# Second attention, routing and FFN by halves of the tokens, the late half's attention between the early half's FFN units

### What does this kernel compute?

```python
# first FFN, end: every token gathers its 4 experts' rows and adds them, weighted
routed = sum(out_e[flat_e, pos] * gate)
x = x + shared + routed
# second attention, one head, no softmax; ctx gives keys and values (4 blocks of 512)
qp = relu(layernorm(x) @ Wq + bias_q)
logits = relu(qp @ kp.T) / sqrt(128) + mask
x = x + relu(logits @ vp)
# second FFN: 32 experts of width 64, all computed for all tokens, and a shared one
h = layernorm(x)
aff = sigmoid(h @ Wr + br)                       # 1024 x 32
top_v, top_i = top_k(aff, 8)
w_full[token, top_i] = top_v / (sum(top_v) + 1e-9)
shared = (silu(h @ Wg_s + bg_s) * (h @ Wu_s + bu_s)) @ Wd_s + bd_s
routed = sum over e of w_full[:, e] * ((silu(h @ Wg[e] + bg[e]) * (h @ Wu[e] + bu[e])) @ Wd[e] + bd[e])
x = x + shared + routed
```

### What was edited?

The order of the work behind the first FFN is rewritten. The tokens are split into an early half (blocks 0 and 1) and a late half (blocks 2 and 3). The early half goes through attention, routing and its 17 FFN units first; then the late half's 17 units follow, so that the units are ordered by half and not by expert pair. Block 2's and block 3's attention, second layernorm and routing are placed between the early half's units, at fixed unit numbers; their masks, and three of their layernorms, move from VectorE to GpSimd. A unit now has one PSUM bank each for gate, up and spread instead of two, and finer semaphores. Since every weight is used twice, far apart, all 16 pairs' weights are loaded into the 16-slot ring of the first FFN while its last 16 experts run, and the hardware loops over units are unrolled.

The diff, cut to its core (lines with + of rewritten functions, the removed lines where they are short):

```diff
...
-            for e in range(NE - RING, NE - XRING):
+            def load_pair(j):
+                dst = f_w[j]
+                sp.dma_start(dst[:, 0, :, :], A["L1_ffn_Wg"][2 * j:2 * j + 2].rearrange("e d i -> d e i")) \
+                    .then_inc(w_slot[j], 16)
+                sp.dma_start(dst[:, 1, :, :], A["L1_ffn_Wu"][2 * j:2 * j + 2].rearrange("e d i -> d e i")) \
+                    .then_inc(w_slot[j], 16)
+                sp.dma_start(f_wd[j], A["L1_ffn_Wd"][2 * j:2 * j + 2].rearrange("e i d -> (e i) d")) \
+                    .then_inc(w_slot[j], 16)
+            for e in range(NE - RING, NE):
                 sp.wait_ge(y_filled, e + 1)
-                load_slots(e + XRING, e % XRING)
+                if e < NE - XRING:
+                    load_slots(e + XRING, e % XRING)
                 store_y(e, e)
-            for e in range(NE - XRING, NE):
-                store_y(e, e)
-            def load_pair(j, r):
-                dst = f_w[r]
-                sp.dma_start(dst[:, 0, :, :], A["L1_ffn_Wg"][bass.ds(2 * j, 2)].rearrange("e d i -> d e i")) \
-                    .then_inc(f_slot[r], 16)
-                sp.dma_start(dst[:, 1, :, :], A["L1_ffn_Wu"][bass.ds(2 * j, 2)].rearrange("e d i -> d e i")) \
-                    .then_inc(f_slot[r], 16)
-                sp.dma_start(f_wd[r], A["L1_ffn_Wd"][bass.ds(2 * j, 2)].rearrange("e i d -> (e i) d")) \
-                    .then_inc(f_slot[r], 16)
-            for r in range(4):
-                load_pair(r, r)
-            with sp.Fori(0, PR // 4 - 1) as q:
-                j0 = 4 * q
-                for r in range(4):
-                    sp.wait_ge(f_acc, NHALF * (j0 + r + 2))
-                    load_pair(j0 + 4 + r, r)
+                load_pair(e - (NE - RING))
...
-            for r in range(NB + 3):
-                if r < NB:
-                    gather(QT * r)
-                if 0 <= r - 1 < NB:
-                    ln_pow(1, r - 1)
-                if r >= 3:
-                    ln_pow(2, r - 3)
-                if r < NB:
-                    gather(QT * r + 1)
+            def layernorm(k, b):
+                pool.wait_ge(ln_rstd[k], b + 1)
+                for i in range(QT * b, QT * (b + 1)):
+                    g.tensor_scalar(h_tok[:, i, :], x_tok[:, i, :], mv[:, i, 0:1], rstd[:, i:i + 1],
+                                    ALU.subtract, ALU.mult).then_inc(ln_norm[k], 1)
+            def add_mask(b):
+                for c in range(2):
+                    pool.wait_ge(s2_relu, 2 * b + c + 1)
+                    scaled = lg[b % 2][:, 2 * c:2 * c + 2, :]
+                    g.tensor_tensor(scaled, scaled, ff0T[:, 2 * c:2 * c + 2, :], ALU.add).then_inc(s2_masked, 1)
+            gather(0)
+            gather(1)
+            gather(2)
+            ln_pow(1, 0)
+            gather(3)
+            gather(4)
+            ln_pow(1, 1)
+            gather(5)
+            ln_pow(2, 0)
+            gather(6)
+            ln_pow(1, 2)
+            ln_pow(2, 1)
+            gather(7)
+            add_mask(2)
+            ln_pow(2, 2)
+            layernorm(2, 2)
+            ln_pow(1, 3)
+            layernorm(1, 3)
+            add_mask(3)
+            ln_pow(2, 3)
+            layernorm(2, 3)
...
+            def weigh1(b):
+                pe.wait_ge(s2_masked, 2 * b + 2)
+                if b:
+                    pe.wait_ge(logits_ready, b)
+                for qt in range(QT):
+                    for kt in range(CTB):
+                        last = t.matmul(PS[:, 7, qt * D:(qt + 1) * D], lg[b % 2][:, kt, qt * P:(qt + 1) * P],
+                                        vp[:, b * CTB + kt, :], start=(kt == 0), stop=(kt == CTB - 1))
+                last.then_inc(o2_filled, 1)
...
+            def turn_weights(h):
+                tiles = range(HALF * h, HALF * (h + 1))
+                pe.wait_ge(w_tok_ready, h + 1)
+                pe.wait_ge(qp_ready, QT * h + 2 + (1 - h))
+                for i in tiles:
+                    last = t.transpose(PS[0:E2 + 1, 4, (i % HALF) * P:(i % HALF + 1) * P], w_tok[:, i, :], ident[:, :])
+                last.then_inc(wT_filled, 1)
+                pe.wait_ge(split_ready, h + 1)
+                pe.wait_ge(s2_relu, 2 * (QT * h + 2 + (1 - h)))
+                split_ps = PS[:, 5, :].bitcast(bf16)
+                for i in tiles:
+                    last = t.transpose(split_ps[0:96, (i % HALF) * P:(i % HALF + 1) * P],
+                                       split[:, i, :, :].rearrange("p s e -> p (s e)"), ident_b[:, :])
+                last.then_inc(wT_filled, 1)
+            def up1(v):
+                h, u = divmod(v, UNITS)
+                cols = hT[:, h * 512:(h + 1) * 512]
+                if u == 0:
+                    rows, w_gate, w_up = I2, w_sh1[:, 0, :], w_sh1[:, 1, :]
+                    pe.wait_ge(ln_evac[2], 2 * h + 2)
+                else:
+                    rows = P
+                    w_gate, w_up = (f_w[u - 1][:, a, :, :].rearrange("d e i -> d (e i)") for a in range(2))
+                    pe.wait_ge(w_slot[u - 1], NE // RING * 48 + 48)
+                if v:
+                    pe.wait_ge(f_silu, v)
+                t.matmul(PS[0:rows, 0, :], w_gate, cols, start=True, stop=True).then_inc(f_filled, 1)
+                if u == 1:
+                    pe.wait_ge(f_h, v)
+                elif v:
+                    pe.wait_ge(f_gated, n_gated(v - 1))
+                t.matmul(PS[0:rows, 1, :], w_up, cols, start=True, stop=True).then_inc(f_filled, 1)
...
+            turn1(0)
+            queries1(0)
+            scores1(0)
+            turn1(1)
+            queries1(1)
+            weigh1(0)
+            scores1(1)
+            turn2(0)
+            route1(0)
+            weigh1(1)
+            turn2(1)
+            route1(1)
+            turn1(2)
+            queries1(2)
+            scores1(2)
+            for v in range(2 * UNITS):
+                up1(v)
+                if v:
+                    down1(v - 1)
+                if v == 0:
+                    turn_weights(0)
+                if v == 1:
+                    weigh1(2)
+                if v == 4:
+                    turn2(2)
+                    turn1(3)
+                if v == 5:
+                    route1(2)
+                    queries1(3)
+                if v == 6:
+                    scores1(3)
+                if v == 8:
+                    weigh1(3)
+                if v == 9:
+                    turn2(3)
+                if v == 10:
+                    route1(3)
+                if v == UNITS - 1:
+                    turn_weights(1)
+                if v % UNITS == 1:
+                    biases(v // UNITS)
+                if v % UNITS:
+                    spread(v)
+            down1(2 * UNITS - 1)
...
+            keep_hT(1, 0, PS[:, 4, 0:S])
+            keep_queries1(0)
+            relu_scores1(0)
+            keep_hT(1, 1, PS[:, 4, 0:S])
+            keep_queries1(1)
+            relu_scores1(1)
+            keep_hT(2, 0, PS[:, 7, S:2 * S])
+            keep_hT(2, 1, PS[:, 7, S:2 * S])
+            exp_logits(0)
+            keep_hT(1, 2, PS[:, 4, 0:S])
+            keep_queries1(2)
+            relu_scores1(2)
+            for v in range(2 * UNITS):
+                silu1(v)
+                if v == 0:
+                    keep_weights(0)
+                if v == 4:
+                    keep_hT(2, 2, PS[:, 7, S:2 * S])
+                    keep_hT(1, 3, PS[:, 4, 0:S])
+                if v == 5:
+                    keep_queries1(3)
+                if v == 6:
+                    relu_scores1(3)
+                if v == 9:
+                    keep_hT(2, 3, PS[:, 7, S:2 * S])
+                if v == 10:
+                    exp_logits(1)
+                if v == UNITS - 1:
+                    keep_weights(1)
...
+            def gated(v):
+                u = v % UNITS
+                rows = I2 if u == 0 else P
+                bias = vec[0:I2, 9:10] if u == 0 else vec[:, 9 + PR + u:10 + PR + u]
+                dve.wait_ge(f_filled, 2 * v + 2)
+                if v >= 2:
+                dst = f_t[v % 2] if u else f_hT[v % 2]
+                ins = v_.scalar_tensor_tensor(dst[0:rows, :], PS[0:rows, 1, :], bias, f_sg[v % 2][0:rows, :],
+                if u:
+                    dve.wait_ge(f_gated, n_gated(v))
+                    dve.wait_ge(f_spread, n_gated(v))
+                    v_.tensor_tensor(f_hT[v % 2][:, :], f_t[v % 2][:, :], PS[:, 2, :], ALU.mult).then_inc(f_h, 1)
+            def finish(h, q):
+                i = HALF * h + q
+                dve.wait_ge(f_acc, UNITS * (h + 1))
+                v_.tensor_tensor(h_tok[:, i, :], x_tok[:, i, :], PS[:, 3 + 3 * h, q * D:(q + 1) * D],
+            combine(0)
+            stats(1, 0)
+            layernorm(1, 0)
+            combine(1)
+            stats(1, 1)
+            add_mask(0)
+            layernorm(1, 1)
+            attended1(0)
+            stats(2, 0)
+            add_mask(1)
```

(300 more changed lines are left out.)

7 lines of the change are left out of this document (removed).

### Where does the old version spend its time?

The page is one execution under the profiler, slowest core; times in us unless marked ns, Lnnn a source line. Parts: engine busy times, 40 slices in busy tenths (PEclk is TensorE's granted clock), DMA queues, the critical chain, the costliest instruction groups (busy, mean ns, idle before and its releaser), DMA issues.

```text
span 817.2 us, 13619 instructions
## 1 busy us (share of the span) xinstructions
PE 687.5 (84%) x4935; PEld 509.1 (62%) x4935; DVE 480.8 (59%) x855; ACT 349.4 (43%) x667; POOL 376.0 (46%) x390
## 2 busy tenths in 40 slices
PE   2668999999999999999998972959995265799997
PEld 1546777777777777677775751649994154555554
DVE  5637778787787777877878467003332345434544
ACT  1236766757667566675675220203331111322221
POOL 4456675675766766667565163760002771000000
PEclk9969999999999999999999995759998578699999
DMA  8700000000000000000000041125753110001110
GB/s 269 227 1 2 2 1 1 2 1 2 2 1 2 1 1 2 1 1 2 1 2 1 1 128 34 39 75 167 219 144 81 48 42 1 0 20 30 39 29 26
DMA packets 55767, 33.61 MB, mean 41 GB/s; under 512 B 13825, under 2 KB 54264, under 8 KB 55578
## 3 DMA queue, kind: packets, MB, share of 16 engines
q1 hardware_dynamic: 51722, 28.53, 12.4%
q0 software_dynamic: 2048, 3.28, 1.4%
q10 hardware_dynamic: 1936, 0.99, 0.5%
HBM read 25.83 MB, written 7.86 MB: 41 GB/s over the span
## 4 chain that ended last, share of the span: by engine, by line
PE 59%; DVE 17%; POOL 9%; issue 6%; ACT 3%; DMA 3%; SPq 1%; POOLq 0%; DVEq 0%; ACTq 0%
PE PS L611 11%; PE PS L713 11%; PE PS L698 7%; DVE rcT L1373 6%; PE PS L972 4%; PE PS L959 3%; PE PS L962 3%; PE PS L869 3%; DVE negm L1365 3%; POOL oT L545 3%; POOL slots_in L535 3%; PE PS L691 3%; PE PS L879 2%; ACT shiftT L1130 2%; PE PS L646 2%
## 5 line engine op out<-in xcount | busy, mean ns | idle before, releaser
L611 PE MATMUL PS<-w_qkv,actT 128*128 128x128 f32 x896 | 128.7, 291 | 5.1 <-DVE actT L1320 2.9
L611 PEld LDWEIGHTS PS<-w_qkv,actT 128*128 128x128 f32 x896 | 110.8, 197 | 31.8 <-issue 23.7
L1365 DVE TENSOR_REDUCE negm<-PS 128x1 bf16<-128x768 f32 x128 | 114.3, 936 | 0.6 <-PE PS L663 0.6
L465 POOL TENSOR_TENSOR rk<-ssm,neg_half 128x8 f32<-128x8 f32 x64 | 106.2, 1659 | 5.3
L698 PE MATMUL PS<-kqT 64*128 64x256 f32 x768 | 99.5, 379 | 0.0
L713 PE MATMUL PS<-pT,v_cur 128*64 128x256 f32 x768 | 89.9, 383 | 0.6 <-issue 0.6
L1110 ACT ACTIVATE pT<-PS,mask_bias 128x512 f32<-128x512 f32 x128 | 80.7, 683 | 12.9 <-PE PS L698 12.9
L698 PEld LDWEIGHTS PS<-kqT 64*128 64x128 f32 x768 | 74.5, 190 | 7.6
L1112 ACT ACTIVATE pT<-PS 128x512 f32<-128x512 f32 x64 | 34.7, 595 | 97.5 <-PE PS L698 97.5
L463 POOL TENSOR_SCALAR ssm<-ss 128x8 f32<-128x8 f32 x64 | 16.2, 252 | 130.1 <-DVE ss L1355 127.4
L713 PEld LDWEIGHTS PS<-pT,v_cur 128*64 128x64 f32 x768 | 52.6, 137 | 33.5 <-issue 10.7
(11 more groups left out here) (229 smaller groups left out, 1226.0 us busy)
## 6 DMA issues: line engine op xcount, KB each, us to landing
slots_in<-zero_row SPq DMA_DIRECT2D x1, 2560.0 KB, 11.3
w_qkv<-slots_in SPq DMA_DIRECT2D x32, 80.0 KB, 2.3
slots_out<-actT SPq DMA_DIRECT2D x32, 80.0 KB, 2.1
w_g<-in_L_ffn_wg SPq DMA_DIRECT2D x16, 128.0 KB, 2.7
w_u<-in_L_ffn_wu SPq DMA_DIRECT2D x16, 128.0 KB, 2.9
oT<-in_L_ffn_wg SPq DMA_DIRECT2D x16, 128.0 KB, 2.4
oT<-in_L_ffn_wu SPq DMA_DIRECT2D x16, 128.0 KB, 2.4
pT<-in_L_ffn_wd SPq DMA_DIRECT2D x16, 128.0 KB, 2.9
```

Source lines behind the costliest of these rows:

```text
L465: link(g.tensor_tensor(rk[:, 8 * j:8 * j + 8], ssm[:, 8 * j:8 * j + 8], neg_half[:, 0:8], ALU.pow))
L611: last = t.matmul(PS[:, bank, i * P:(i + 1) * P], actT[:, m // HP, tile_i * P:(tile_i + 1) * P], w_qkv[:, a, cols], start=True, stop=True)
L1365: v_.tensor_reduce(negm[:, i, h:h + 1], PS[:, M_BANK + 2 * h:M_BANK + 2 * h + 2, 0:NKEY // 2], AX.XY, ALU.max, negate=True).then_inc(m_rea ...
```

### How fast was the old version?

| what | value |
|---|---|
| median of 3 runs | 818.39 us |
| profiled execution, its own time | 818.9 us |
| its span in the trace | 817.2 us |
| mean granted TensorE clock | 0.921 |
| busy: TensorE, VectorE, ScalarE, GpSimd | 687.5, 480.8, 349.4, 376.0 us |
| DMA over the span | 33.61 MB, 41 GB/s |

### What did the forecast say?

It took TensorE to bound the 34 units at 2.9 us each; 25 us saved before the first routed unit, less 15 of late work and 5 of waits, saved 5 us: 813 us, range 802 to 825.

### Did it help?

Change in run time: +0.42%.

The kernel took 820.03 us after the change (median of 20 runs, 818.66 to 822.42) against 817.35 us before, in 20 runs beside it. The ratio is 1.0042, with a 95% interval from 1.0029 to 1.0056: slower by 0.4%, where 813 us and a gain were forecast. The profiled execution has a span of 818.0 us, a mean granted clock of 0.916 and busy times of 682.2 (TensorE), 479.2 (VectorE), 352.7 (ScalarE) and 385.3 us (GpSimd); the sums hardly moved, so the difference has to be looked for in the order of the work.

A forecast was written before the change was run, and what follows sets the result against it.

The forecast's parts named there:

- The step that failed: Before the second FFN: nothing up to the last gather gets shorter; savings lie only between that gather and the first routed unit.
- The first routed unit: Start of the second FFN's routed units: forecast at about 690 instead of 714.91, 25 us earlier.
- Fewer gathers: Before the first routed unit: six of eight gathered tiles suffice, so the last two tiles' gather, about 10 us, drops out.
- All that follows, attention and routing of half the tokens: Between gathers and first routed unit: two rounds of attention drop out and routing is shorter, within the 25 us gain.
- Late attention, routing and the late shared unit: Between the second FFN's units: late queries, scores, transposes, biases, weighing matmuls and shared unit add about 15 us.
- TensorE's waits: Between the second FFN's units: TensorE waits in order for rounds over VectorE and GpSimd, allowed 5 us.
- The way to slower that was named: Early half's 17 units: waits and one-bank PSUM buffers break TensorE's stream, lower clock; 17 us, about 830; slower 0.23.

### Why was the prediction wrong?

The main cause of the slowdown: the 48 loads of the second FFN's weights were placed in SyncE's queue between the stores of the first FFN's last 16 experts, 45 of them ahead of the last store. Each takes about 0.45 us to issue, and the last store, on which GpSimd's first gather of the experts' rows waits, went out at 634.88 instead of 623.87 us. With the loads issued behind the last store the changed kernel took 810.9 us instead of 820.0; with the early loads alone the kernel before took 828.7 us instead of 817.8; with the loads cut to 1 KB or less, but issued in the same places, the kernel stayed slow (823.0 us, one run), with the DMA share between 610 and 620 us down from 0.59 to 0.27.

The step that failed is the first one. The prediction began with "up to the last gather nothing in front of the second FFN gets shorter" and went on as if nothing there could get longer either. It counted the change only from the gather on, and left the loads, which the diff moves in front of the gather, out of the sum: a term put at nothing without a reason, which measured 11.2 us. That 820.0 us still lies in the stated range of 802 to 825 is luck, since the term that moved the time was not among those that made the range.

The trace before had what was needed. The issues on SyncE mostly take 0.43 to 0.47 us each, and for the experts just before the last 16, with three loads, a slot load (an expert's input rows) and a store each, the queue was already the slower one: stores 2.44 us apart, where TensorE took 2.14 us for an expert (L350 is the store, L879 the last matmuls of an expert on TensorE).

```profile
593.64 0.44 SPq L350 DMA_DIRECT2D slots_out<-actT  x1
...
596.08 0.44 SPq L350 DMA_DIRECT2D slots_out<-actT  x1
```

```profile
610.70 0.87 PE PS L879 x8
...
612.84 0.87 PE PS L879 x8
```

It caught up with the last 16 experts because those had one slot load and a store, about 1 us together (stores at 600.55 and 601.52), or the store alone. The change filled that slack: five issues and then four per expert, 2.5 and 2.0 us, so the lag never came down. Seven steps of 2.5 and eight of 2.0 us are 33.5 us from the first to the last of the 16 stores, where the kernel before took 24.3 (599.54 to 623.87): an estimate of 9 us. The trace after shows 35.5 (599.36 to 634.88), because two of the issues there took 1.37 and 1.35 us.

The Trainium skill, "DMA: Bandwidth & Descriptors", section "Issuing engines are not separate DMA queues", says that starting DMAs from several engines only saves the sequencer's time to initiate them, and that this time is usually small beside the DMA itself. No run here starts these loads from another engine, so the first half is not shown. For one DMA the second half is borne out here, about 0.45 us against the 1.88 us that the last store took to land, a quarter; but 45 issues in one queue, ahead of what is waited for, cost 11 us.

Point by point, the other terms:

- The first routed unit was put 25 us earlier. From the first gather on, the gain was 28.7 us (88.5 us before, 59.8 after), and only the common start was 11.2 us late. The sum was close, but not its parts. Fewer gathers were put at about 10 us; from the first gather to the last one on the chain it took 45.4 us before (626.44 to 671.88) and 26.1 after (637.65 to 663.78), 19.3 less, because the chain now passes five gathered tiles and not eight. All that follows, attention and routing of half the tokens, brought 9.4 us (43.0 before, 33.7 after), where the forecast left about 15. That the two errors cancel is in part luck.
- Late attention, routing and the late shared unit between the units were put at 15 us of work, and TensorE's waits at 5 us. From the first routed unit to the last down projection the kernel took 18.9 us longer (115.7 against 96.8). TensorE was busy 13.0 us longer in it (107.6 against 94.6), and idle 5.8 us longer (8.0 against 2.2), so both terms were near. The two windows, before and after (length, then busy time of TensorE first):

```profile
714.91:811.70 96.79, 94.56 (x409) 54.70 (x409) 46.08 (x65) 21.98 (x32) 0.00 (x0) 0.98 0.10 25
```

```profile
697.43:813.08 115.65, 107.60 (x508) 69.71 (x508) 58.18 (x119) 30.27 (x46) 10.06 (x14) 0.97 0.01 3
```

- Most of the idle time after the change is three waits of 2.2 us for layernorms that were moved to GpSimd, where two tiles take 1.6 us (L552, 0.80 us each) and VectorE takes 0.35 us for one. What they would have cost on VectorE was not tried. A fourth wait, 0.6 us up to 747.82, lies behind ScalarE: after the late exponential it takes 1.28 us to load the table for SiLU again.

```profile
PE PS L955 <- POOL h_tok L552: 4.4, 2, 2.2
PE PS L949 <- POOL h_tok L552: 2.2, 1, 2.2
PE PS L996 <- ACT w_qkv L1287: 0.6, 1, 0.6
```

- The way to slower that was named, TensorE's stream broken and the early half's units at the lower clock, happened only in one place: between 718 and 722 us, right behind two of those waits, the granted clock was 0.54, near the lower level of 1.2 GHz, and the unit's gate and up records took 1.71 us for two instead of 0.86. That cost some 2 us, not 17, and before the change the first routed unit ran as slowly (2.00 and 1.71 us), so it hardly counts in the 18.9 us.

```profile
718.00:722.00 4.00, 4.00 (x9) 1.84 (x9) 0.84 (x2) 1.03 (x2) 0.00 (x0) 0.54 0.00 0
722.00:742.00 20.00, 17.82 (x94) 12.68 (x94) 8.13 (x16) 4.80 (x8) 5.02 (x6) 1.00 0.00 1
```

With the loads behind the stores the changed kernel took 810.9 us, 2 us below the 813 of the prediction: without the term that was left out, the sum comes out.

### What carries over to other kernels?

A queue that issues DMAs is an engine with its own time: count the issues per period (here about 0.5 us from one to the next, for 64 KB and for 1 KB alike) against the period of the work it serves, and see whether anything behind them in the same queue is waited for. A prefetch that is free in bytes belongs behind the transfer that the critical path needs, if its data aren't wanted until later: here over 60 us lay between the last store and the first use of those weights. Issuing such loads from another engine's queue is a second way, which no run here tried. And when a diff moves loads to another stage, that stage belongs in the sum, even if the change is about another one.

### What did the runs show of the hardware?

- The issue of a load on SyncE took 0.45 to 0.48 us (medians of the three kinds of load) for 64 KB, and 0.43 to 0.47 us for 1 KB or less.
- Now and then an issue takes much longer, in every kernel here (1.35 us for a load at 621.41 after the change, 1.37 us for a store at 606.80, 2.01 us for a load at 577.71); what causes it wasn't tried.
- 48 loads beside 32 gathers, at a DMA share of 0.74 in their fullest 10 us shown, went with a stretch from the first gather to the first routed unit that was only 1.2 us longer than with the loads ahead of the gathers (61.0 against 59.8 us, one profile each).
- The stores landed a median 1.8 us after their issue before the change and 1.9 after it, though the weights' loads ran between them: the gather's delay came from when the stores were issued.
